# Joints between attention passes: order of TensorE's work, place of two weight roundings, order of split terms

## The edit

- After passes 0 and 2, Q and K of both first pairs of the next pass are projected ahead of the last `attend`, and its first scores come right behind that `attend`. The order of the ring of banks and ACT's list follow.
- In pass 0 the fourth piece of V is projected ahead of the scores of unit 1, and ACT rounds w2 behind the exponential of unit 1, where it had been ahead of Q and K of pair 2.
- The second Wo is rounded by ACT in two parts inside pass 2, behind the V piece 2, where it had been one instruction ahead of the last emptying of the feed-forward. DVE's two low parts of it move into the softmaxes of pass 2.
- `split_product` can take the terms with one operand's low part last, and wait for the low part only there: the weights' low part for the first Q and K of pass 0, the tokens' low part for the first Q of the other passes.
- The last two pairs of the output projection run over all four tiles at once in passes 0 to 2, where they had run over tiles 0 and 1 and then 2 and 3.

```diff
--- before.py
+++ after.py
@@ -92,7 +92,7 @@
         if p == 1:
             order += [("f", 0, 0), ("f", 0, 1)]
         elif p < PASSES - 1:
-            order += qk(p + 1, 0)
+            order += qk(p + 1, 0, 1)
         order += [(p, "o", 6), (p, "o", 7)] if p < PASSES - 1 else [
             (p, "o", 6), (p, "o", 6, "b"), (p, "o", 7), (p, "o", 7, "b")]
         if p == 1:
@@ -101,8 +101,6 @@
             order += [("f", 1, f) for f in range(KH)]
             order += [("x", "layer 1", i) for i in range(HT)]
             order += qk(2, 0, 1)
-        elif p < PASSES - 1:
-            order += qk(p + 1, 1)
     for s in range(D_OUT):
         order += [("int8", 1, 2 * s), ("int8", 1, 2 * s + 1), ("product", 1, s)]
     return {key: n for n, key in enumerate(order)}
@@ -506,24 +504,35 @@
                     mm = pe.transpose(bank[:, k * P:(k + 1) * P], xq[:, i, k * P:(k + 1) * P], identb[:, :])
                 mm.then_inc(act_full, 1)
 
-            def split_product(out, lhsT, rhs):
+            def split_product(out, lhsT, rhs, late=None, ready=None):
 
                 terms = [(k, a, b) for k in range(KD) for a, b in PARTS]
-                for k, a, b in terms:
+                if late is not None:
+                    terms.sort(key=lambda term: term[late] == LO)
+                    first = [term[late] for term in terms].index(LO)
+                for n, (k, a, b) in enumerate(terms):
+                    if late is not None and n == first:
+                        ready()
                     mm = pe.matmul(out, lhsT(a, k), rhs(b, k), start=((k, a, b) == terms[0]),
                                    stop=((k, a, b) == terms[-1]))
                 return mm
 
             def project_qk(p, pair):
 
-                if pair == 0:
-                    pe.wait_ge(xt_lo, (p + 1 + (p >= HALVES) * HALVES) * HT)
                 for which, name in enumerate("qk"):
-                    if pair == 0:
-                        pe.wait_ge(lo_ready, p // HALVES * PIECES + QK_PIECES + (p == 0 and name == "k") * 2)
+                    late, ready = None, None
+                    if pair == 0 and p == 0:
+                        pe.wait_ge(xt_lo, HT)
+                        pe.wait_ge(hi_ready, QK_PIECES + which * 2)
+                        late, ready = 1, lambda: pe.wait_ge(lo_ready, QK_PIECES + which * 2)
+                    elif pair == 0:
+                        pe.wait_ge(lo_ready, p // HALVES * PIECES + QK_PIECES)
+                        if name == "q":
+                            pe.wait_ge(act_emptied, A["x", "layer 1" if p == HALVES else p - 1, HT - 1] + 1)
+                            late, ready = 2, lambda: pe.wait_ge(xt_lo, (p + 1 + (p >= HALVES) * HALVES) * HT)
                     col = which * HDIM + pair * P
                     split_product(a_use((p, name, pair))[:, :], lambda a, k: wqkv[:, a, k, col:col + P],
-                                  lambda b, k: xt[:, b, k, :]).then_inc(act_full, 1)
+                                  lambda b, k: xt[:, b, k, :], late, ready).then_inc(act_full, 1)
 
             def project_v(p, n):
 
@@ -718,8 +727,12 @@
                     project_qk(p, 2)
                     project_qk(p, 3)
                     project_v(p, 2)
-                scores(p, 1)
-                project_v(p, 3)
+                if p == 0:
+                    project_v(p, 3)
+                    scores(p, 1)
+                else:
+                    scores(p, 1)
+                    project_v(p, 3)
                 project_qk(p, 4)
                 project_qk(p, 5)
                 project_v(p, 4)
@@ -755,9 +768,13 @@
                     out_hi(p, (4, 5))
                     attend(p, 3)
                     out_lo(p, (4, 5))
-                for tiles in ((0, 1), (2, 3)):
-                    out_hi(p, (6, 7), tiles)
-                    out_lo(p, (6, 7), tiles)
+                if p < PASSES - 1:
+                    out_hi(p, (6, 7))
+                    out_lo(p, (6, 7))
+                else:
+                    for tiles in ((0, 1), (2, 3)):
+                        out_hi(p, (6, 7), tiles)
+                        out_lo(p, (6, 7), tiles)
 
             def up_some(half, *fs):
                 for f in fs:
@@ -771,11 +788,11 @@
             warm_up()
             for s in range(HALVES * D_OUT):
                 embed(s)
-            def next_scores(p):
+            def next_qk(p):
+                project_qk(p, 0)
                 project_qk(p, 1)
-                scores(p, 0)
-
-            attention(0, 2, lambda: project_qk(1, 0), lambda: next_scores(1))
+
+            attention(0, 2, lambda: next_qk(1), lambda: scores(1, 0))
             attention(1, 3, lambda: up_some(0, 0, 1), lambda: up_some(0, 2, 3))
             up_some(0, 4, 5, 6, 7)
             turn("ffn", 4)
@@ -787,7 +804,7 @@
             down(1, 1)
             project_qk(2, 0)
             project_qk(2, 1)
-            attention(2, 6, lambda: project_qk(3, 0), lambda: next_scores(3))
+            attention(2, 6, lambda: next_qk(3), lambda: scores(3, 0))
             attention(3, None, None, None)
 
             for s in range(D_OUT):
@@ -932,7 +949,7 @@
                         ins.then_inc(y_rows, 1)
                 ins.then_inc(act_emptied, 1)
 
-            def attention(p, fill, fill_more):
+            def attention(p, fill):
 
                 if p % HALVES == 1:
                     exp(p, 0)
@@ -946,7 +963,6 @@
                     empty_qk(p, 0, 1)
                     empty_v(p, 2)
                     round_wo0()
-                    round_w2()
                 empty_qk(p, 2)
                 if p == HALVES:
                     exp(p, 0)
@@ -956,6 +972,8 @@
                 empty_k(p, 3)
                 if p > 0:
                     empty_v(p, 2)
+                if p == HALVES:
+                    round_wo1()
                 empty_v(p, 3)
                 empty_qk(p, 4)
                 if p > 0:
@@ -963,6 +981,7 @@
                 empty_qk(p, 5)
                 if p == 0:
                     exp(p, 1)
+                    round_w2()
                 empty_v(p, 4)
                 if p == 0:
                     act.wait_ge(w1_lo, 1)
@@ -986,7 +1005,6 @@
                     empty_o(p, 2)
                     fill()
                     empty_o(p, 3)
-                    fill_more()
                 else:
                     empty_product(0, 0)
                     empty_product(0, 1)
@@ -1004,6 +1022,12 @@
                 for k, hi in enumerate(wo0_hi):
                     pairs = slice(k * PAIRS // 2, (k + 1) * PAIRS // 2)
                     act.activation(hi[:, :, :], raw_wo[0][:, pairs, :], ACT.Copy).then_inc(wo_hi_ready, 1)
+
+            def round_wo1():
+                act.wait_ge(loaded["wo1"], 16)
+                for part in range(2):
+                    pairs = slice(part * PAIRS // 2, (part + 1) * PAIRS // 2)
+                    act.activation(wo1_hi[:, pairs, :], raw_wo[1][:, pairs, :], ACT.Copy).then_inc(wo_hi_ready, 1)
 
             def round_w2():
                 act.wait_ge(loaded["w2"], 16)
@@ -1018,9 +1042,10 @@
             act.wait_ge(loaded["bqkv0"], 16)
             act.wait_ge(setup, 1)
             act.wait_ge(lo_ready, QK_PIECES)
-            attention(0, lambda: empty_qk(1, 0), lambda: empty_qk(1, 1))
+            attention(0, lambda: empty_qk(1, 0, 1))
             act.wait_ge(loaded["b1"], 16)
-            attention(1, lambda: empty_up(0, 0, 1), lambda: empty_up(0, 2, 3))
+            attention(1, lambda: empty_up(0, 0, 1))
+            empty_up(0, 2, 3)
             pieces = INIT_ORDER[1]
             empty_up(0, 4)
             split_hi(1, pieces[0])
@@ -1036,16 +1061,14 @@
             empty_up(1, 3, 4)
             split_hi(1, pieces[5])
             empty_up(1, 5, 6)
-            act.wait_ge(loaded["wo1"], 16)
-            act.activation(wo1_hi[:, :, :], raw_wo[1], ACT.Copy).then_inc(wo_hi_ready, 1)
             empty_up(1, 7)
             empty_turn("layer 1")
             act.wait_ge(loaded["bqkv1"], 16)
             act.wait_ge(setup, 2)
             act.wait_ge(lo_ready, 2 * PIECES)
             empty_qk(2, 0, 1)
-            attention(2, lambda: empty_qk(3, 0), lambda: empty_qk(3, 1))
-            attention(3, None, None)
+            attention(2, lambda: empty_qk(3, 0, 1))
+            attention(3, None)
             centre(7, 1, 0, 2)
             keep_h(0)
             centre(8, 1, 2, HT)
@@ -1206,12 +1229,11 @@
                 dve.tensor_tensor(wo_lo[0][:, pairs, :], raw_wo[0][:, pairs, :],
                                   wo0_hi[part][:, :, :].bitcast(F32), ALU.subtract).then_inc(wo_lo_ready, 1)
 
-            def split_wo1():
-                dve.wait_ge(wo_hi_ready, 3)
-                for part in range(2):
-                    pairs = slice(part * PAIRS // 2, (part + 1) * PAIRS // 2)
-                    dve.tensor_tensor(wo_lo[1][:, pairs, :], raw_wo[1][:, pairs, :],
```

(11 more changed lines are left out.)

## The program it belongs to

```python
h = tok(x)                                    # patches @ W + b + position
h = h + attn0(layernorm(h))                   # 16 heads of 64, causal inside an image
h = h + ffn0(layernorm(h))                    # 256 -> 1024 -> 256, fp8-like rounding of h and w2
h = h + attn1(layernorm(h))                   # the same attention with alibi added to the scores
h = h + ffn1(layernorm(h))                    # int8 product 256 x 256
def attn(x):
    q, k, v = x @ Wq + bq, x @ Wk + bk, x @ Wv + bv
    s = softmax(q @ k.T / 8 + mask)
    return (s @ v) @ Wo + bo
```

## The kernel as it stood

| | us |
|---|---|
| median of 3 runs | 307.85 (307.61 to 308.5) |
| profiled execution, device time | 307.42 |
| its span | 305.3 |
| PE busy | 287.3 (94%) |
| DVE busy | 220.8 (72%) |
| ACT busy | 161.7 (53%) |
| POOL busy | 98.1 (32%) |
| chain that ended last, by engine | PE 70%, DVE 17%, ACT 6% |
| granted PE clock, mean | 0.985 of full |

### Profiler output for the unedited kernel

The page is one execution under the profiler, slowest core; times in us unless marked ns, Lnnn a source line. Parts: engine busy times, 40 slices in busy tenths (PEclk is TensorE's granted clock), DMA queues, the critical chain, the costliest instruction groups (busy, mean ns, idle before and its releaser), DMA issues.

```text
span 305.3 us, 7845 instructions
## 1 busy us (share of the span) xinstructions
PE 287.3 (94%) x3371; PEld 239.8 (79%) x3374; DVE 220.8 (72%) x436; ACT 161.7 (53%) x286; POOL 98.1 (32%) x108
## 2 busy tenths in 40 slices
PE   8999989999889999999999799999998999999932
PEld 7788778889688888898888678788887888878921
DVE  0069789999549888970688899988834949868283
ACT  1037793764633457836467644475753445776141
POOL 3010420306333203545142540021733310759313
PEclk9999999999999999999999999999999999999995
DMA  5999500000000000400470000000000000001102
GB/s 181 302 397 412 178 3 2 2 3 0 4 0 2 0 2 3 130 13 2 159 289 0 0 3 1 2 2 2 2 2 2 0 2 0 2 3 36 36 0 69
DMA packets 9281, 17.19 MB, mean 56 GB/s; under 512 B 1440, under 2 KB 6944, under 8 KB 8736
## 3 DMA queue, kind: packets, MB, share of 16 engines
q1 hardware_dynamic: 9248, 16.71, 15.2%
HBM read 15.66 MB, written 1.05 MB: 55 GB/s over the span
## 4 chain that ended last, share of the span: by engine, by line
PE 70%; DVE 17%; ACT 6%; issue 2%; SPq 2%; DMA 1%; POOL 1%; DVEq 0%; ACTq 0%
PE banks L513 40%; PE banks L575 5%; PE dslot L609 5%; PE dslot L621 4%; PE dslot L553 4%; PE dslot L610 4%; DVE pt L1301 4%; DVE work L1267 4%; PE dslot L693 3%; PE dslot L682 2%; SPq L332 2%; DMA early<-patches_dram 1%; POOL xt L374 1%; PE dslot L643 1%; PE banks L494 1%
## 5 line engine op out<-in xcount | busy, mean ns | idle before, releaser
L513 PE MATMUL banks<-xt,wqkv 128*128 128x512 f32 x384 | 92.0, 394 | 0.7 <-POOL xt L374 0.6
L513 PEld LDWEIGHTS banks<-xt,wqkv 128*128 128x128 f32 x384 | 71.6, 188 | 17.4 <-POOL xt L374 0.9
L513 PE MATMUL banks<-wqkv,xt 128*128 128x512 f32 x192 | 51.0, 403 | 0.0
L1301 DVE STREAM_TRANSPOSE pt<-work 32x512 f32<-32x512 f32 x64 | 45.0, 703 | 1.2
L513 PEld LDWEIGHTS banks<-wqkv,xt 128*128 128x128 f32 x192 | 34.9, 188 | 8.1
L420 POOL TENSOR_TENSOR ot_lo<-early,ot_hi 128x512 fp32r<-128x512 f32 x16 | 20.5, 1300 | 62.2 <-ACT ot_hi L867 62.2
L420 POOL TENSOR_TENSOR ot_lo<-ot_full,ot_hi 128x512 fp32r<-128x512 f32 x14 | 17.9, 1300 | 53.5 <-ACT ot_hi L867 53.5
L1267 DVE TENSOR_TENSOR work<-dslot,alibi 32x512 f32<-32x512 f32 x32 | 22.0, 687 | 16.9 <-PE dslot L553 16.0
L610 PE MATMUL dslot<-wo_lo,ot_hi 128*128 128x256 f32 x128 | 30.6, 279 | 0.0
L1267 DVE TENSOR_TENSOR work<-dslot,keep 32x512 f32<-32x512 f32 x32 | 22.0, 687 | 10.3 <-PE dslot L553 9.4
L366 POOL TENSOR_TENSOR rstd<-veps,mhalf 128x4 f32<-128x4 f32 (+1 forms) x9 | 9.5, 1054 | 60.3 <-DVE veps L1093 60.3
(11 more groups left out here) (127 smaller groups left out, 504.3 us busy)
## 6 DMA issues: line engine op xcount, KB each, us to landing
work<-wqkv_dram SPq DMA_DIRECT2D x6, 512.0 KB, 9.6
early<-wqkv_dram SPq DMA_DIRECT2D x6, 512.0 KB, 5.0
ot<-w_dram SPq DMA_DIRECT2D x2, 1024.0 KB, 13.9
early<-patches_dram SPq DMA_DIRECT2D x2, 768.0 KB, 7.9
wo<-wo_dram SPq DMA_DIRECT2D x1, 1024.0 KB, 14.6
early<-wo_dram SPq DMA_DIRECT2D x1, 1024.0 KB, 8.8
early<-tok_w_dram SPq DMA_DIRECT2D x6, 128.0 KB, 2.9
early<-patches_dram SPq DMA_DIRECT2D x6, 128.0 KB, 3.1
```

The costliest lines, as they stand in the source:

```text
L513: mm = pe.matmul(out, lhsT(a, k), rhs(b, k), start=((k, a, b) == terms[0]), stop=((k, a, b) == terms[-1]))
L1301: last = dve.transpose(pt[rows, q % 2, :, near], S[rows, q % 2, :, :])
```

## A guess before measuring

PE, busy 94% of the span, was taken to bound the kernel, so only its waits could be won back: 2.4 + 1.2 + 1.7 + 0.2 - 0.5 = 5.0 us, giving 302.8 us, range 301.3 to 305.0.

## Measured

Change in run time: -1.7%.

The changed kernel takes 302.88 us (median of 4 runs, 302.46 to 303.16); the kernel before, on the same chip, took 308.18 us (4 runs, 307.61 to 308.72). The ratio is 0.9826, with a 95% interval of 0.9805 to 0.9846: 5.3 us, or 1.7%, faster. The profiled executions took 307.42 us before and 302.90 us after, with spans of 305.3 and 301.0 us; the traces therefore show 4.3 us of span, a little less than the medians do.

What follows compares the result with a forecast made beforehand.

Steps and rivals of the forecast that it cites:

- The score waits and DVE's wait at the joints: Joints 0 to 1 and 2 to 3: score waits of 0.8 us each vanish, plus 1.2 us for DVE's softmax at the first.
- The score wait in pass 0: Unit 1 of pass 0: V piece ahead of the scores and w2's rounding moved later remove a 0.8 us wait for ACT.
- The second Wo: Ahead of pass 2: moving ACT's rounding removes waits of 1.1 us (transposes) and 0.6 us (first Q, for POOL), 1.7 us.
- The late weight terms: Start of pass 0: taking the terms with the weights' low part last may give 0.2 us.
- New waits: Costs: 0.3 us for moved rounding and DVE's low parts of Wo, 0.2 us for later first tiles from the single sweep.
- DVE as the danger: Passes 1 to 3: late softmaxes make each attend wait about 0.5 us, joints give nothing; 309.5 us; chance of slower 0.03.

## Looking back

### Why the prediction came out as it did

The median fell by 5.3 us, to 302.88 us, where a fall of 5.0 us to 302.8 us was forecast. The total was close, and in part by luck: one step failed, and terms that were too large and terms that were too small made up for one another.

The main cause of the gain is the order of the work at the joints of the passes. The changed kernel projects both pairs of Q and K of the next pass ahead of the last product with V and has the scores behind it. With the old order put back alone, and all else as changed, the kernel took 306.69 us where the changed kernel took 302.88. In the traces the joint of passes 0 and 1 fell from 10.18 to 7.90 us and that of passes 2 and 3 from 8.90 to 7.90 us, and with the old order they were 9.74 and 8.91 us. (An attend is the product of one unit's softmax with V; a joint runs here from the attend of a pass's third unit to the first scores of the next pass.) The second cause is the place of the second Wo's rounding: with it back ahead of pass 2 the kernel took 304.11 us, and the feed-forward's transposes waited their old 1.12 us. The kernel before with these two parts alone had the whole gain: 302.27 us beside 307.64, ratio 0.9826.

- **The score waits and DVE's wait at the joints** (forecast 0.8 + 0.8 + 1.2 = 2.8 us). Right, and a little small: the two joints gave 2.28 + 1.00 = 3.28 us. A wait costs more than its idle time: without one the attend starts 0.07 us before the matmuls of Q and K ahead of it end (83.08 against 77.36 + 5.79). The attend behind DVE's wait took 1.21 us on the chain and 1.09 us without a wait, and the 24 matmuls of Q and K took 3.03 + 3.05 us in two runs and 5.79 us in one. The scores behind each joint gave another 0.23 us (1.16 us after a wait, 0.93 us without), which is not in the 3.28. The reason given for DVE, that Q and K of one pair (2.96 us) cover 1.2 us, is what the timeline shows: PE came at 83.08 us to an attend whose softmax DVE had finished at about 81.1 us.
- **The score wait in pass 0** (forecast 0.8 us, from a piece of V ahead of the scores of unit 1 and ACT's rounding of w2 moved behind the exponential of unit 1). This step failed: the wait went and 0.86 us was gained by the product with V of unit 0, but the stretch from the first scores to the product of unit 2 grew from 38.55 to 39.04 us. The rounding, 1.90 us of ACT, held up ACT's emptying just when PE had used its four banks; PE's weight loads waited 0.54 us and its matmuls 0.65 us for banks. From the product of unit 0 to that of unit 1 the pass took 11.83 us, and 10.53 us with w2 alone back in its old place: 1.3 us lost. Even with w2 back only 0.2 us of the gain was left at the product of unit 2 (38.33 us, against 38.53 us with all of pass 0 as before). DVE works nearly without a gap through pass 0, so ACT stood 1.57 us before the next exponential, and PE's transposes waited 0.54 us for what ACT empties behind it.
- **The second Wo** (forecast 1.7 us). The mechanism was right, the division wrong. Its rounding alone is worth 1.0 us in the stretch. The wait of Q for the tokens' low parts, 0.9 us of the stretch, is gone with either the moved rounding or the late terms: with the rounding put back PE started Q at 172.99 us while POOL worked until 173.82 us, and the kernel with the two parts and no late terms has no such wait either.
- **The late weight terms** (forecast 0.2 us). Of that order: from the first V to the first scores 10.00 to 10.31 us in five kernels with them, 10.37 and twice 10.70 us in three without.
- **New waits** (forecast 0.3 us for the moved roundings and 0.2 us for the single sweep of the output projection). Both mis-sized. The moved rounding of w2, counted as falling where PE has banks in hand, cost the 1.3 us above, of which 0.7 us was left at the product of unit 2; the moved Wo cost nothing, as the stretch that holds it in pass 2 is 40.47 us before and 40.48 us after. The sweep cost 1.2 us. DVE's normalised tokens for the feed-forward of the first half start 14.26 us behind the last attend of pass 1, and 13.32 us with two sweeps, so the transposes wait 0.52 us for them. POOL's low parts then take 3.82 us instead of 3.12, so the next product waits 0.55 us; the trace puts that wait down to "issue", but PE starts 0.1 us behind POOL's end. With two sweeps again both waits were gone, and the sum of stretches fell from 260.12 to 258.88 us.
- **DVE as the danger** (the way to a slower kernel: softmaxes late in passes 1 to 3). It did not come: in no trace after pass 0 does an attend wait for DVE. Its price was not the sum of its terms either: twelve waits of half a microsecond and the 2.8 us of the joints on top of 302.8 us make 311.6 us, not 309.5.

What stays open: the medians differ by 5.3 us and the spans by 4.3 us. The start varies by more than a microsecond between executions (the first scores stood between 36.98 and 38.62 us in eight traces), which covers the difference but isn't tied to any part.

### What to carry to other kernels

Where one engine waits at a joint for another to empty what it has just produced, put an independent piece of work between the producer and its reader; here that cost no work and gave 2.3 us at one joint and 1.0 us at the other. Before counting a wait as gain, ask which engine sets the pace to the end of that stretch, and compare the clock at landmarks behind it: in pass 0 the 0.86 us gained by the product of unit 0 were gone by that of unit 2, to ACT's rounding of w2 and, where that was put back, mostly to ACT's wait for DVE. When a change has several parts, time the few that explain the gain alone; here the rest cost as much as it brought.

### What the runs showed of the hardware

POOL's four subtractions of 128 x 256 (two inputs from SBUF) took 2.78 us in the changed kernel from 169.31 to 172.09 us, where DVE was idle until 171.03 us, and 3.95 us with the old rounding at 169.87 us, where DVE's subtraction of Wo (2.90 us, also two inputs from SBUF) ran beside them from 168.77 us and its addition to h, again with two, from 172.38 us. In the feed-forward of the first half they took 3.12 us with 0.5 us, and 3.82 us with 1.0 us, of DVE's low parts of the weights beside their start. The Trainium skill, in "GPSIMD Engine Reference", section "Key points", says that GpSimd shares its SBUF interfaces with VectorE and contends with DVE instructions that have two SBUF inputs; the trace agrees, with 2.78 against 3.95 us. So moving such work of DVE away from a place can also shorten POOL's there.

A run of 64 small matmuls took 0.93 us on the chain when PE came to it busy and 1.16 us when it had waited, so such a wait cost 0.23 us more than the idle time shown.
